# Attention and feed-forward layer: one unit's probability blocks exchanged through DRAM, and a second issuer for the other's

### What does this kernel compute?

```
def attention(q, k, v, ...):              # q = layernorm(x), k = v = ctx
    qh, kh, vh = heads(q @ Wq.T + bq), heads(k @ Wk.T + bk), heads(v @ Wv.T + bv)
    scores = where(causal, qh @ kh.T / sqrt(32), -inf)
    return merge(softmax(scores) @ vh) @ Wo.T + bo
x = x + attention(...)
x = x + gelu((layernorm(x) @ U1) @ V1 + b1) @ U2 @ V2 + b2
```

### What does the change do?

Unit 1 of each group is exchanged by way of a DRAM tensor: one transfer writes all of `halfway[1]`, SyncE waits until it has landed, and four transfers read it back into `turned[1]`, one for each partition quarter of the destination. VectorE may overwrite `halfway[1]` when the write has landed. Of unit 0's sixteen transfers SyncE issues the first twelve and GpSimd the last four, each counted on its own semaphore.

```diff
+        PAIRS = [(i, (i + d) % Q) for d in range(Q) for i in (0, 2, 1, 3)]
+        BY_POOL = 4
...
+        parked_dram = nc.dram_tensor("parked_probs", (P, HG * (NT - 1) * P), FP32).ap()
+        def turned_block(u, i, j):
+            return halfway[u][i * (P // Q):(i + 1) * (P // Q), j, :, :, :].rearrange("p h k c -> p (h k c)")
+        def arrived(u, i, j):
+            return turned[u][j * (P // Q):(j + 1) * (P // Q), i, :, :, :].rearrange("p h k c -> p (h k c)")
+        def exchange_ready(eng, grp, u):
+            eng.wait_ge(blocked, (2 * grp + u + 1) * HG)
+            if grp:
+                eng.wait_ge((weighed, av_done)[u], grp)
...
             def exchange(grp, u):                                   # SyncE
-                sp.wait_ge(blocked, (2 * grp + u + 1) * HG)
-                if grp and u == 0:
-                    sp.wait_ge(weighed, grp)
-                if grp and u == 1:
-                    sp.wait_ge(av_done, grp)
-                w = P // Q
-                for d in range(Q):
-                    for i in (0, 2, 1, 3):
-                        j = (i + d) % Q
-                        sp.dma_start(turned[u][j * w:(j + 1) * w, i, ...], halfway[u][i * w:(i + 1) * w, j, ...]).then_inc(exchanged[u], 16)
+                exchange_ready(sp, grp, u)
+                if u == 0:
+                    for i, j in PAIRS[:-BY_POOL]:
+                        sp.dma_start(arrived(u, i, j), turned_block(u, i, j)).then_inc(exchanged[u], 16)
+                else:
+                    w = P // Q
+                    sp.dma_start(parked_dram, halfway[u][:, :, :, :, :].rearrange("p j h k c -> p (j h k c)")).then_inc(parked, 16)
+                    sp.wait_ge(parked, (grp + 1) * 16)
+                    for j in range(Q):
+                        sp.dma_start(turned[u][j * w:(j + 1) * w, :, :, :, :].rearrange("p i h k c -> p i (h k c)"),
+                                     parked_dram.rearrange("(i r) (j n) -> r i j n", i=Q, j=Q)[:, :, j, :]).then_inc(exchanged[u], 16)
...
+            def exchange(grp):                                      # GpSimd
+                exchange_ready(pool, grp, 0)
+                for i, j in PAIRS[-BY_POOL:]:
+                    pool.dma_start(arrived(0, i, j), turned_block(0, i, j)).then_inc(exchanged_pool, 16)
...
                     if g == 1 and kind != "last":
                         rstds(b + 1)
+                    exchange(grp)
                     if g == 3:
...
             def turn_blocks(b, g, u):                               # VectorE
-                if grp:
-                    dve.wait_ge(exchanged[u], grp * EXCHANGES)
+                if grp and u == 0:
+                    dve.wait_ge(exchanged[0], grp * 16 * (len(PAIRS) - BY_POOL))
+                    dve.wait_ge(exchanged_pool, grp * 16 * BY_POOL)
+                if grp and u == 1:
+                    dve.wait_ge(parked, grp * 16)
...
             def weigh(grp, u, half):                                # TensorE
-                if u < 2:
-                    pe.wait_ge(exchanged[u], (grp + 1) * EXCHANGES)
+                if u == 0:
+                    pe.wait_ge(exchanged[0], (grp + 1) * 16 * (len(PAIRS) - BY_POOL))
+                    pe.wait_ge(exchanged_pool, (grp + 1) * 16 * BY_POOL)
+                if u == 1:
+                    pe.wait_ge(exchanged[1], (grp + 1) * 16 * Q)
```

More of the change, by code:

```diff
@@ L177, in attention_phase @@
         exchanged = [sem(f"exchanged{u}") for u in range(2)]
+        exchanged_pool = sem("exchanged_pool")
+        parked = sem("parked")
         weighed = sem("weighed")
@@ L207, in attention_phase @@
         TURNS = 3
-        EXCHANGES = 16 * Q * Q
+        PAIRS = [(i, (i + d) % Q) for d in range(Q) for i in (0, 2, 1, 3)]
+        BY_POOL = 4
         def blocks(j):
@@ L400, in exchange @@
             def exchange(grp, u):
-                sp.wait_ge(blocked, (2 * grp + u + 1) * HG)
-                if grp and u == 0:
-                    sp.wait_ge(weighed, grp)
-                if grp and u == 1:
-                    sp.wait_ge(av_done, grp)
-                w = P // Q
-                for d in range(Q):
-                    for i in (0, 2, 1, 3):
-                        j = (i + d) % Q
-                        sp.dma_start(turned[u][j * w:(j + 1) * w, i, :, :, :].rearrange("p h k c -> p (h k c)"),
-                                     halfway[u][i * w:(i + 1) * w, j, :, :, :].rearrange("p h k c -> p (h k c)")).then_inc(exchanged[u], 16)
+                exchange_ready(sp, grp, u)
[9 more added lines that the diff above has]
+                                     parked_dram.rearrange("(i r) (j n) -> r i j n", i=Q, j=Q)[:, :, j, :]).then_inc(exchanged[u], 16)
             def store_x1(b, left):
```

### What does the profiler show before the change?

One profiled execution on the slowest core, in us unless ns is written; L12 is line 12 of the kernel. 1 busy time (PEld: TensorE's weight loads), 2 busy tenths in 40 slices (PEclk: granted clock), 3 DMA queues, 4 the chain that ended last, 5 costly groups with the idle time before them and its releaser, 6 DMA issues. The chain is left out here.

```text
span 1115.4 us, 20404 instructions
## 1 busy us (share of the span) xinstructions
PE 950.7 (85%) x7205; PEld 722.9 (65%) x7205; DVE 693.9 (62%) x1880; ACT 645.1 (58%) x1683; POOL 107.4 (10%) x136
## 2 busy tenths in 40 slices
PE   5998789978978997897899789787628899999998
PEld 5776567656656765665576566655526677777776
DVE  4676567656647765664776566466633666666655
ACT  4667456645645764564566456554521767766675
POOL 1001110100111010011101001100010100000000
PEclk9999899988989998898999889998868999999999
DMA  8233554554475456446544644635573555655445
GB/s 264 63 100 73 146 157 111 126 140 122 110 141 158 116 115 152 118 113 147 151 113 116 148 122 110 147 92 159 111 149 104 131 133 131 130 126 135 95 90 145
DMA packets 95530, 142.43 MB, mean 128 GB/s; under 512 B 22466, under 2 KB 39362, under 8 KB 95300
## 3 DMA queue, kind: packets, MB, share of 16 engines
q1 hardware_dynamic: 86980, 124.35, 42.5%
q0 software_dynamic: 8448, 16.78, 9.2%
HBM read 65.55 MB, written 16.78 MB: 74 GB/s over the span
## 5 line engine op out<-in xcount | busy, mean ns | idle before, releaser
L711 DVE CUSTOM_DVE_ANT_0 score_ps<-score_ps,causal_add 128x128 f32<-128x128 f32 (+3 forms) x512 | 233.0, 522 | 90.8 <-PE score_ps L963 90.8
L574 ACT ACTIVATE probs_wide<-score_ps,shift 128x512 f32<-128x512 f32 (+1 forms) x256 | 159.8, 642 | 83.9 <-DVE shift L711 83.9
L984 PE MATMUL out_ps<-turned,vc 128*32 128x128 f32 x1792 | 74.9, 314 | 102.1 <-DMA turned<-halfway 102.0
L984 PEld LDWEIGHTS out_ps<-turned,vc 128*32 128x32 f32 x1792 | 55.9, 125 | 131.1 <-issue 89.1
L702 DVE STREAM_TRANSPOSE halfway<-probs_wide 128x512 f32<-128x512 f32 (+1 forms) x256 | 140.4, 604 | 0.3 <-ACT probs_wide L574 0.3
L1263 DVE TENSOR_TENSOR hT<-gelu,hT 128x512 fp32r<-128x512 f32 x128 | 87.9, 689 | 70.0 <-ACT hT L1250 69.8
L574 ACT ACTIVATE probs_last<-score_ps,shift 128x256 f32<-128x256 f32 (+1 forms) x256 | 104.1, 426 | 41.4 <-DVE shift L711 41.4
L1243 ACT ACTIVATE gelu<-psf,b1c 128x512 f32<-128x512 f32 x128 | 88.1, 688 | 49.0 <-PE psf L1384 45.2
L562 ACT ACTIVATE turned<-ring 128x512 f32<-128x512 f32 x64 | 35.8, 596 | 137.4 <-PE ring L970 137.3
L963 PE MATMUL score_ps<-k,q 32*128 32x512 f32 (+3 forms) x1024 | 96.1, 467 | 20.7 <-ACT probs_wide L574 13.2
L874 PE MATMUL ring<-xnT,wqT 128*128 128x512 f32 x384 | 107.3, 417 | 6.2 <-DVE xnT L688 6.2
(11 more groups left out here) (126 smaller groups left out, 1408.3 us busy)
## 6 DMA issues: line engine op xcount, KB each, us to landing
turned<-halfway SPq DMA_DIRECT2D x512, 64.0 KB, 2.0
turned<-halfway SPq DMA_DIRECT2D x512, 48.0 KB, 1.9
xbuf<-in_x_dram SPq DMA_DIRECT2D x8, 1024.0 KB, 5.7
vc<-in_ctx_dram SPq DMA_DIRECT2D x8, 1024.0 KB, 6.2
xres<-x_scratch SPq DMA_DIRECT2D x8, 1024.0 KB, 9.1
xres<-in_x_dram POOLq DMA_DIRECT2D x8, 1024.0 KB, 10.0
x_scratch<-xres SPq DMA_DIRECT2D x32, 256.0 KB, 2.4
vc<-x_scratch SPq DMA_DIRECT2D x32, 256.0 KB, 9.1
```

The source lines that it names most:

```text
L574: done = nc.scalar.activation(probs[u][:, h, c0:c1], score_ps[:, h, c0:c1], ACT.Exp, scale=-1.0, bias=shift[:, par, h, i:i + 1], accum_out ...
L711: done = nc.vector.tensor_tensor_reduce(out=score_ps[:, h, c0:c1], in0=score_ps[:, h, c0:c1], in1=causal_add[:, S - (c1 - c0):S], scale=1. ...
L984: done = nc.tensor.matmul(out.rearrange("p (i c) -> p i c", i=Q), values, turned[u][:, :, h, kt, :], start=(kt == 0), stop=(kt == qt))
```

### How long did it take before?

| | before |
|---|---|
| median of 3 runs | 1112.46 us (1109.69 to 1117.66) |
| profiled execution: its time, its span | 1117.22 us, 1115.4 us |
| granted TensorE clock, mean | 0.942 |
| PE, DVE, ACT, POOL busy | 950.7, 693.9, 645.1, 107.4 us |
| DMA | 142.43 MB, mean 128 GB/s |

### Faster or slower?

The kernel now needs 6.8% less time.

| | before | changed |
|---|---|---|
| median | 1111.08 us (1109.24 to 1117.66, 4 runs) | 1036.32 us (1035.50 to 1039.33, 4 runs) |
| ratio | | 0.9322, 95% interval 0.9278 to 0.9366 |
| span of the profiled execution | 1115.4 us | 1034.5 us |
| granted TensorE clock, mean | 0.942 | 0.976 |
| last weighing of unit 1 begins at | 839.32 us | 758.61 us |

The account below looks back on a forecast made before the run. The prediction took SyncE's issuing of exchange transfers to pace the attention stage. A gain of 68 us from TensorE's waits plus 12 us from the clock made 80 us, giving 1032 us, range 985 to 1085 us.

Parts of the forecast that it names:

- What makes them late is the issuing of transfers rather than their bytes: Attention stage: exchanged blocks, TensorE's largest wait (102.0 us), come late through SyncE's issuing, 0.67 us each, not their bytes.
- SyncE sets the pace: Attention stage: a group's 32 issues need at least 21.4 us of SyncE, of 24.8 us available; its queue nearly always lags.
- The gain as SyncE's time per group: Attention stage: SyncE needs 15.3 us a group instead of 21.4, so most groups get blocks in time; gain 68 us.
- The arrival of unit 1: Exchange: the second unit's last block arrives 17.7 us after the group's start, 3.9 us before TensorE's 21.6 us are up.
- The sum: Whole kernel: 68 us of TensorE's wait gone, 34 us left standing, plus 12 us from the clock: 80 us, giving 1032 us.
- The term for the clock: Attention stage: TensorE's granted clock, 0.92 over the stage and 0.50 right after a wait, gives back 12 us.
- The feared side: Unit 1's write must land before SyncE continues; about 6 us more per group gives about 1130 us; slower by over 1%: 0.07.

### Why the prediction came out right, and which of its steps did not

The change made the kernel faster by 75 us: 1036.3 us against 1111.1, ratio 0.932; 1032 was forecast.

**The main cause.** SyncE spends 0.6 us, and 0.9 us beside large transfers, on each transfer that it issues. In the kernel before, the blocks of unit 0 (the last tile of query rows) in each fourth group and of unit 1 (the tile before it) in each first group came 6 and 3.6 us after TensorE wanted them, and those of the last group 18.5 and 5.3 us. What makes them late are the issues in their own chain, from the moment the exchange may begin to its last block. Giving GpSimd four of SyncE's 32 issues a group, with everything else as before, took the kernel to 1047.1 us, 65 of the 75 us; putting four useless 16 KB issues back on SyncE in that kernel took it to 1099.4 us. Half the bytes in every exchange transfer, at the same count, gave 1104.0 us. Count and not bytes is what made the blocks late.

**"What makes them late is the issuing of transfers rather than their bytes": right**, by the runs with useless issues and with half the bytes.

**"SyncE sets the pace": half right.** It was read as a rate, a group of 24.8 us with 21.4 us of issuing in it. The traces show groups of 23.3 us without a wait in both kernels: there SyncE keeps up, barely, with 32 issues in 21.2 us. It falls behind where a group has little TensorE work and a 1,024 KB transfer stands in or beside the queue. With the two residual transfers of each batch (a broadcast by SyncE, GpSimd's accumulating transfer) cut from 1,024 to 32 KB the kernel took 1060.6 us and waits for unit 1, most of them under 3 us, stood in 23 of the 32 groups; with that broadcast only issued some 10 us earlier, ahead of the third group's unit 1, the kernel took 1108.9 us, and the 6 us wait stood one slot earlier, for that unit 1. So it is a pace just short of binding, which large transfers make bind.

**The gain as SyncE's time per group: wrong, though the total does not show it.** The forecast reckoned 15.3 us of SyncE a group instead of 21.4 and gave no split. Shared out by these 6.1 us, the four issues given to GpSimd (2.7 us) would bring 33 of the 75 us, and the way through DRAM (3.4 us) 42; counted by issues, four of fifteen, GpSimd's would bring a quarter. Measured alone, GpSimd's four brought 65 us, and the way through DRAM 27 us (1084.9 us). Nor is SyncE's slack what counts: with the way through DRAM alone it waited 132.4 us in all for leave to begin the next group's exchange, with GpSimd's four alone 54.2 us, and the second kernel is the faster one. Unit 0's exchange, the one with the long wait, is shortened most by fewer issues of its own.

**The arrival of unit 1: right in plain groups, 5 us short in the first of each batch.** Unit 1 was to arrive 17.7 us after the group's start. The write was put at 4.6 us and lands in 3.7 at the median; the reads were put at 0.67 us an issue and 2.4 us to land, and took 0.44 and 3.8. In the third group of the batch shown the last read is issued by 13.8 us after the first transfer (267.37 to 281.16 us), so it lands some 17 us after it, an estimate from these figures. In the first group of a batch the write is issued behind a 1,024 KB load, and the reads can be issued only 8 to 9 us after it, as SyncE's queue in the changed kernel shows (start, duration, transfer, count):

```profile
310.99 7.49 SPq L424 DMA_DIRECT2D turned<-halfway  x12
318.58 0.53 SPq L414 DMA_DIRECT2D vc<-in_ctx_dram  x1
319.20 0.49 SPq L428 DMA_DIRECT2D parked_probs<-halfway  x1
328.17 1.75 SPq L431 DMA_DIRECT2D turned<-parked_probs  x4
```

TensorE gets the blocks at 333.89 us, 22.9 us after the start, having waited 3.3 us. That the large transfers would keep part of the wait was forecast; that unit 1's wait in the first groups would hardly shrink (25.9 to 20.0 us in all) was not.

**The sum: two sizes missed that cancelled, by luck.** Of the wait of 102 us 34 were to stay and 68 to go; 47.7 stayed and 54.4 went. The clock was to give back 12 us and gave 27 (TensorE busy 654.4 to 627.4 us). The term for the clock was guessed low, where a row bore on it: after a wait of 6 us the next 32 matmuls take 1.93 us instead of 1.08, and the projections behind them are slow too (seven of their matmuls took 2.43 us there and 1.87 us at the same place of a group without the wait). In the traces 54.4 and 27 make 81 us, beside the 80 forecast; the medians differ by 75.

**What the way through DRAM is good for.** The whole change beat GpSimd's four issues alone by 10.7 us (1036.3 and 1047.1 us; the ratios' intervals, up to 0.9366 and from 0.9353, overlap slightly, the times themselves, up to 1039.3 and from 1045.3 us, do not). In the profiled executions the two are within 1 us of each other in the middle of the last batch (TensorE weighs unit 0 of its second group at 704.81 and 704.05 us), and 9 us apart at the last weighing (758.61 and 767.68 us). In the last two groups TensorE has no projections to make, and stands waiting for the exchange. That exchange is late for one more reason: its first transfer is issued straight behind loads for the feed-forward stage, and this one issue occupied SyncE for 7.7 us before, 7.9 us in the changed kernel and 8.0 us with GpSimd's four alone. The weighing of the last unit 0 in TensorE's timeline, changed kernel (idle time before it in brackets):

```profile
751.00 1.94 PE L1016 MATMUL out_ps<-turned,vc 128*32 128x128 f32 x32 [10.72 <-DMA turned<-halfway]
```

with GpSimd's four issues alone:

```profile
757.68 1.93 PE L1008 MATMUL out_ps<-turned,vc 128*32 128x128 f32 x32 [13.15 <-DMA turned<-halfway]
```

and before:

```profile
829.38 1.94 PE L984 MATMUL out_ps<-turned,vc 128*32 128x128 f32 x32 [18.51 <-DMA turned<-halfway]
```

This is one execution each, and no run isolates the last batch, so it is read from traces and not shown by experiment.

**The feared side did not come.** The write's landing blocks SyncE 4.2 us a group (133.8 us over 32 times), and twice the exchange traffic for unit 1 raised the DMA share of the stage from 0.51 to 0.66. Neither made SyncE late: it now waits 150.8 us in all for leave to start the next group, where it waited 28.5.

The Trainium skill, page "DMA: Bandwidth & Descriptors", section "Issuing engines are not separate DMA queues", says that starting transfers from several engines at once saves only the issuing sequencer's time, "which is usually small relative to the DMA itself". That issuing time is saved agrees with the runs: four useless issues put back on SyncE took 52 of the 65 us away again. As to its size this case is the exception: 0.6 us of issue stands beside a landing of 2.0 us, sixteen stand in a row, and four of them moved to another engine were worth 65 us.

### What carries over to other kernels?

Where one engine issues many small transfers, add up its issues between the moment the exchange may begin and the moment its data are needed; if that chain comes near the work in between, take issues off that very chain before looking at bytes, and a second issuing engine may be all that is needed. Do not share the expected gain out by number of issues: ask of each wait which issues lie ahead of it. A large transfer in a queue without slack delays whatever follows; moving it moved the wait here. Slack in the queue takes that transfer out of the way, but does not shorten the chain behind it. And a long wait costs again in the granted clock.

### What did the runs show of the hardware?

In these runs SyncE's time for an issue hardly depends on bytes, but on the kind of transfer. From SBUF to SBUF on 32 partitions it was 0.59 us at the median for 64 and 48 KB and for 32 and 24 KB alike; four 16 KB transfers from SBUF to DRAM took 1.70 us (0.42 each), and four of 192 KB back from DRAM 1.75 us (0.44 each). GpSimd issued four of 64 KB from SBUF to SBUF in 1.98 us (0.50 each). Beside the large residual transfers the mean was 0.89 us (25 issues in 22.27 us) and single issues beside large transfers lasted up to 2.1 us, with one exception. The first issue behind the feed-forward loads in the last batch lasted 7.7 us before and 7.9 us in the changed kernel with 64 KB, and 8.2 us with 16 KB in the kernel with the useless issues, while the DMA engines were busy throughout (share 0.95 and more from 734 to 746 us of the changed kernel).

The Trainium skill, page "DMA: Bandwidth & Descriptors", section "Specifications", puts the first byte at about 1 us when GpSimd issues and 0.6 us when SyncE does. In the kernel with four useless issues added on SyncE the same 64 KB blocks landed a median of 2.4 us after GpSimd's issue and 2.0 us after SyncE's, a difference of the same size, though to the landing and not to the first byte; in the changed kernel both took 2.5 us.

The granted clock makes a long wait cost more than several short ones of the same sum: in the kernel before, the 32 matmuls behind a 6 us wait took 1.93 us, the lower of the two levels (1.2 GHz); in the changed kernel, behind waits of 1.2 to 1.9 us, they took 1.08 us, the upper one (2.4 GHz). In between it varied: with the way through DRAM alone, behind waits of 2.9 to 3.8 us, they took anything from 1.08 to 1.94 us.
